# Down-projection weights dequantised inside the FFN, with the score tiles and norms of layer 1 reordered

**Trace summary.** The page is one execution under the profiler, slowest core; times in us unless marked ns, Lnnn a source line. Parts: engine busy times, 40 slices in busy tenths (PEclk is TensorE's granted clock), DMA queues, the critical chain, the costliest instruction groups (busy, mean ns, idle before and its releaser), DMA issues.

```text
span 4596.7 us, 76959 instructions
## 1 busy us (share of the span) xinstructions
PE 3623.5 (79%) x20241; PEld 1516.8 (33%) x20241; DVE 2912.7 (63%) x7144; ACT 2123.3 (46%) x4657; POOL 1939.9 (42%) x4116
## 2 busy tenths in 40 slices
PE   6867878888886637777777777777777777899998
PEld 3432222232233312333333333333333333344443
DVE  4656777777733448888888888888788885000001
ACT  0102333333331157777777777777777774000000
POOL 7777887778840034344344434434433431000000
PEclk8876787888797756767767767767767766999999
DMA  2233233232112210000000000000000000300003
GB/s 79 68 74 59 49 61 62 56 62 52 36 47 54 64 44 16 12 19 19 11 20 18 12 20 18 12 19 19 12 19 19 11 12 4 116 9 9 0 0 82
DMA packets 299877, 158.09 MB, mean 34 GB/s; under 512 B 235312, under 2 KB 256816, under 8 KB 299344
## 3 DMA queue, kind: packets, MB, share of 16 engines
q1 hardware_dynamic: 292176, 130.25, 12.9%
q0 software_dynamic: 7168, 22.03, 1.5%
HBM read 105.79 MB, written 45.61 MB: 33 GB/s over the span
## 4 chain that ended last, share of the span: by engine, by line
issue 23%; PE 21%; POOLq 11%; DVE 6%; POOL 5%; DVEq 2%; DMA 1%; ACT 1%; SPq 0%; ACTq 0%
PE banks L1663 8%; POOLq L854 5%; PE banks L1671 4%; PE banks L268 2%; PE banks L1599 2%; DVE top L968 2%; POOL pmove L837 1%; DVEq L955 1%; POOLq L838 1%; DVE y L1057 1%; POOL pgap L847 1%; POOLq L844 1%; POOL pflag L834 1%; POOLq L856 1%; POOLq L846 1%
## 5 line engine op out<-in xcount | busy, mean ns | idle before, releaser
L777 ACT ACTIVATE junk<-S,probe 128x256 bf16<-128x256 f32 (+6 forms) x1568 | 1277.1, 820 | 78.8 <-POOLq L895 58.1
L653 PE MATMUL banks<-K,Q 128*128 128x512 bf16 (+3 forms) x1472 | 585.2, 439 | 384.8 <-DVE S L921 212.9
L786 ACT ACTIVATE PT<-banks 128x512 f32<-128x512 f32 (+1 forms) x640 | 348.4, 545 | 402.5 <-PE banks L704 384.9
L1392 ACT ACTIVATE gPT<-banks 128x1024 f32<-128x1024 f32 x320 | 299.7, 937 | 499.9 <-PE banks L1310 352.9
L900 POOL TENSOR_TENSOR probe<-excess,cnt 128x7 f32<-128x7 f32 x192 | 40.0, 209 | 962.3 <-ACT junk L777 961.4
L960 DVE TENSOR_SCALAR_CACHE_REDUCE y<-S,probe 128x256 bf16<-128x256 f32 (+6 forms) x448 | 393.6, 878 | 47.3 <-issue 0.2
L1278 PE MATMUL banks<-gK,gQ 128*128 128x512 bf16 (+3 forms) x768 | 280.7, 394 | 179.3 <-DVE gmax L1435 130.8
L921 DVE TENSOR_SCALAR_CACHE_REDUCE S<-banks 128x640 f32<-128x640 f32 (+7 forms) x512 | 381.3, 751 | 55.7 <-PE banks L656 53.2
L1663 PE MATMUL banks<-ffn_x,w_gu 128*128 128x512 f32 x896 | 387.5, 595 | 12.1 <-DMA w_gu<-gate_up_weights 12.1
L968 DVE MAX8 top<-banks 128x8 f32<-128x256 f32 (+6 forms) x448 | 371.4, 829 | 29.7 <-issue 19.5
L720 PE MATMUL banks<-PT,V 128*32 128x128 f32 x4608 | 336.2, 339 | 57.4 <-ACT PT L786 35.1
(11 more groups left out here) (222 smaller groups left out, 6431.2 us busy)
## 6 DMA issues: line engine op xcount, KB each, us to landing
gQ<-qkT SPq DMA_DIRECT2D x128, 128.0 KB, 4.2
Q<-qkT SPq DMA_DIRECT2D x256, 64.0 KB, 2.1
qkT<-parts SPq DMA_DIRECT2D x96, 160.0 KB, 2.4
o<-attended SPq DMA_DIRECT2D x32, 256.0 KB, 3.0
K<-qkT SPq DMA_DIRECT2D x256, 32.0 KB, 2.0
gate_up_weights<-dq_res POOLq DMA_DIRECT2D x32, 224.0 KB, 2.3
w_gu<-gate_up_weights SPq DMA_DIRECT2D x14, 512.0 KB, 8.2
xin<-in_x SPq DMA_DIRECT2D x16, 256.0 KB, 2.8
```

What stands on the lines that cost most here:

```text
L653: mm = nc.tensor.matmul(ps[:, lo:hi], b["Q", k][:, r, j * P:(j + 1) * P], b["K", k][:, lo:hi], start=True, stop=not (diagonal or lacking i ...
L777: nc.scalar.activation(b["junk", (m + k) % 2][:, 0:width(j)], b["S", k % 2][:, r, x:x + width(j)], ACT.Sign, bias=b["probe", k % 2][:, r, ...
L786: nc.scalar.activation(b["PT", slot(s)][:, :, 0:wide], score_T(s)[:, :, 0:wide], ACT.Exp).then_inc(sem("p_ready_1"), 1)
L1392: nc.scalar.activation(b["PT", slot(s)][:, :, 0:wide], score_banks(s).rearrange("p a (h q) -> p (a h) q", h=2)[:, :, 0:wide], ACT.Exp).the ...
```

**Timings so far.**

- median of 3 runs: 4607.17 us (4603.09 to 4609.07)
- the profiled execution: its own time: 4598.39 us
- its span: 4596.7 us
- mean granted TensorE clock: 0.775 of full speed
- layer 0 attention: about 312 to 1337 us
- layer 1 projection: about 1416 to 1645 us
- layer 1 attention: about 1650 to 3905 us
- FFN: about 3905 to 4513 us
- busy: TensorE, VectorE, ScalarE, GpSimd: 79%, 63%, 46%, 42%

**Reference program.**

```python
xn = layernorm(x)
x = x + attn0(xn) + lora_moe0(xn)
xn = layernorm(x)
# layer 1 attention, head dim 16
draft = einsum('bhqd,bhkd->bhqk', qr, kr) + causal
mask  = 0 at the 128 largest of each row of draft, -max elsewhere, and causal
attn  = softmax(draft / sqrt(16) + mask) @ v @ Wo.T
# layer 1 FFN, M = 1792: codes of 4 bits, one absmax for 64 weights
Wg, Wu, Wd = (NF4_CODE[q].reshape(-1, 64) * absmax[:, None] for each)
h = silu(xn @ Wg.T) * (xn @ Wu.T)
x = x + attn + h @ Wd.T
```

**Patch.** Four things. The 294 dequantising steps leave layer 0's attention, and with them the store of the down weights to HBM and their reload: VectorE does them in the FFN, 11 after each product h of the first two token blocks, straight into the SBUF tile that TensorE reads. For that the FFN is reordered: gate and up of two token blocks, then down of both. In layer 1's attention score tiles 10 to 15 of the wave after next, which TensorE issued in its last step of a wave, come as 8 to 11 there, 12 and 13 after step 0 and 14 and 15 after step 1 of the next wave. The normalisation of the last query pair goes from behind VectorE's count into its middle. In the projection of layer 1 the squares of all 16 tiles are kept, and the sums over heads and their copy are done once at the end.

```diff
-                if l == 1:                       # project_tensor, in each tile
-                    pe.wait_ge(sem("squared_1"), CREDIT + i + 1)
-                    pe.wait_ge(sem("norms_kept_1"), CREDIT + i)
-                    for c in range(RB - 1):
-                        mm = nc.tensor.matmul(NORM_PS[:, c * 8:c * 8 + 8], b["sq", k][:, c, :], by_head[:, :], start=True, stop=True)
-                    mm.then_inc(sem("norms_done_1"), 1)
...
             over_tiles(pe, body)
+            if l == 1:
+                pe.wait_ge(sem("squared_1"), NT)
+                for i in range(NT):
+                    for c in range(RB - 1):
+                        mm = nc.tensor.matmul(NORM_PS[:, i // NB, c * 8:c * 8 + 8, i % NB], b["sq"][:, i, c, :], by_head[:, :],
+                                              start=True, stop=True)
+                mm.then_inc(sem("norms_done_1"), 1)
...
-                    act.wait_ge(sem("norms_done_1"), CREDIT + i + 1)
-                    nc.scalar.activation(norms[:, seq, :, bass.ds(pos, 1)].rearrange("p h a -> p (h a)"), NORM_PS,
-                                         ACT.Copy).then_inc(sem("norms_kept_1"), 1)
...
+            if l == 1:
+                act.wait_ge(sem("norms_done_1"), 1)
+                nc.scalar.activation(norms[:, :, :, :], NORM_PS, ACT.Copy)
...
-        STORES_AT = {NSTEP - 3: range(0, 4), NSTEP - 2: range(4, 10), NSTEP - 1: range(10, NTILE)}
+        STORES_AT = {NSTEP - 3: range(0, 4), NSTEP - 2: range(4, 8), NSTEP - 1: range(8, 12)}
+        LATE_STORES_AT = {0: range(12, 14), 1: range(14, NTILE)}
...
+                    if before and following and i in LATE_STORES_AT:
+                        for n in LATE_STORES_AT[i]:
+                            stored_scores(n, w + 1, (k + 1) % PAIR_BUFFERS, store_tile(w - 1))
...
-            def count4(w, k):
+            def count4(w, k, between):
...
+                    if j == 4:
+                        between()
...
                 if here:
-                    count4(w, two)
-                if not isinstance(w, int) or w >= 2:
+                    count4(w, two, lambda: long_before and normalise(3, w - 2, two))
+                elif long_before:
                     normalise(3, w - 2, two)
...
-                        for n in CHUNKS_AT[s]:                 # group_vector
-                            largest(n, u + 1)
-                            if down and n < DOWN_STEPS:
-                                down_step(n, u, k % 2)
+                        for n in CHUNKS_AT[s]:
+                            largest(n, u + 1)
...
             with pe.Fori(0, TB // 2) as t:                     # ffn_tensor
                 for k in range(2):
                     tb = t * 2 + k
...
+                for k in range(2):
+                    tb = t * 2 + k
+                    pe.wait_ge(sem("h_ready_f"), CREDIT + (tb + 1) * MC)
+                    for a in range(TW // P):
+                        pe.wait_ge(sem("down_added_f"), CREDIT + tb * (TW // P) + (a - 3))
+                        for m in range(MC):
+                            if a == 0:
+                                pe.wait_ge(sem("down_made"), m + 1)
+                            mm = nc.tensor.matmul(banks[:, 4 + a, :], b["h"][:, k, m, a * P:(a + 1) * P], b["wd"][:, m, :],
+                                                  start=(m == 0), stop=(m == MC - 1))
+                        mm.then_inc(sem("down_done_f"), 1)
...
+            for t in range(TB // 2):                           # ffn_vector
                 for k in range(2):
                     tb = t * 2 + k
                     for m in range(MC):
+                        v.wait_ge(sem("sil_ready_f"), CREDIT + tb * MC + (m + 1))
+                        v.wait_ge(sem("down_done_f"), CREDIT + (tb - 1) * (TW // P))
+                        dve.tensor_tensor(b["h"][:, k, m, :], banks[:, 2 + m % 2, :], b["sil", m % 2][:, :],
+                                          ALU.mult).then_inc(sem("h_ready_f"), 1)
+                        if t == 0:
+                            for at in range((k * MC + m) * DOWN_RATE, (k * MC + m + 1) * DOWN_RATE):
+                                if at < MC * DOWN_STEPS:
+                                    down_step(at // DOWN_STEPS, at % DOWN_STEPS)
```

More of the change, by code:

```diff
@@ L87 @@
 DOWN_STEPS = 21
+DOWN_RATE = 11
 TARGET = TOP - 3.4
@@ L101, in kernel_program @@
     w_d = nc.dram_tensor("gate_up_weights", [2, KC, P, M], F32, kind="Internal").ap()
-    wd_d = nc.dram_tensor("down_weights", [MC, P, D], F32, kind="Internal").ap()
     ctx = ExitStack()
@@ L183, in project_buffers @@
             if l == 1:
-                for k in range(2):
-                    b["sq", k] = sb(c, f"sq{k}", [P, RB, P], BF16)
+                b["sq"] = sb(c, "sq", [P, NT, RB, P], BF16)
             if l == 0:
@@ L203, in kernel_program @@
         ZT_PS = banks[0:NE * NR, 7, 0:P]
-        NORM_PS = banks[:, 6, 0:H]
+        NORM_PS = banks[:, 6, :].rearrange("p (s h j) -> p s h j", s=2, h=H)
         N_WEIGHTS = [9, 3]
@@ L257, in transpose_x @@
                 mm.then_inc(sem(f"x_transposed_{l}"), 1)
-            credit(pe, l, "x_transposed", "qkv_done", "gl_done", "r_transposed", "z_transposed", "up_done", "norms_done")
+            credit(pe, l, "x_transposed", "qkv_done", "gl_done", "r_transposed", "z_transposed", "up_done")
             pe.wait_ge(sem(f"weights_in_{l}"), 16 * N_WEIGHTS[l])
@@ L310, in copy_x @@
                 nc.scalar.activation(b["xT", k][:, :, :], TX_PS, ACT.Copy).then_inc(sem(f"xT_ready_{l}"), 1)
-            credit(act, l, "sd_ready", "xT_ready", "part1_ready", "zT_ready", "squared", "norms_kept")
+            credit(act, l, "sd_ready", "xT_ready", "part1_ready", "zT_ready")
             act.wait_ge(sem(f"consts_ready_{l}"), 1)
@@ L329, in body @@
                     act.wait_ge(sem("part1_ready_1"), CREDIT + i + 1)
-                    act.wait_ge(sem("norms_done_1"), CREDIT + i - 1)
-                    nc.scalar.activation(b["sq", k][:, 0:RB - 1], b["parts", k][:, 0, 0:RB - 1], ACT.Square)
-                    nc.scalar.activation(b["sq", k][:, RB - 1], b["parts", k][:, 0, RB - 1], ACT.Square,
+                    sq = b["sq"][:, bass.ds(i, 1)].rearrange("p a c n -> p (a c) n")
+                    nc.scalar.activation(sq[:, 0:RB - 1], b["parts", k][:, 0, 0:RB - 1], ACT.Square)
+                    nc.scalar.activation(sq[:, RB - 1], b["parts", k][:, 0, RB - 1], ACT.Square,
                                          accum_out=key_norms[:, seq, bass.ds(pos, 1)]).then_inc(sem("squared_1"), 1)
-                    act.wait_ge(sem("norms_done_1"), CREDIT + i + 1)
-                    nc.scalar.activation(norms[:, seq, :, bass.ds(pos, 1)].rearrange("p h a -> p (h a)"), NORM_PS,
-                                         ACT.Copy).then_inc(sem("norms_kept_1"), 1)
                 if l == 0:
@@ L1077, in turn @@
                 two, b2 = k % 2, (k - 1) % 2
+                long_before = not isinstance(w, int) or w >= 2
                 if here:
-                    count4(w, two)
-                if not isinstance(w, int) or w >= 2:
+                    count4(w, two, lambda: long_before and normalise(3, w - 2, two))
+                elif long_before:
                     normalise(3, w - 2, two)
@@ L1166, in group_buffers @@
             b["ones"] = sb(c, "gones", [P, P], BF16)
[L1167 to L1173, removed]
             return b
@@ L1219, in spread_max @@
                                   b["turned", half][3 * h:3 * h + 3, :]).then_inc(sem(f"nm_in{half}{k}_0"), 16)
[L1221 to L1233, removed]
             def store(u):
@@ L1238, in store @@
                 eng.dma_start(o_d[0][u].rearrange("(c p) d -> p c d", p=P), b["O", k][:, :, :]).then_inc(sem(f"o_out{k}_0"), 16)
-            credit_dma(eng, "o_out0_0", "o_out1_0", "down_out0", "down_out1")
+            credit_dma(eng, "o_out0_0", "o_out1_0")
             eng.wait_ge(sem("att_consts_0"), 1)
@@ L1248, in group_sync @@
                 load(u)
-            for c in range(2):
-                load_down(c)
             for u in range(UNITS):
[L1252 to L1255, removed]
                 if u + 1 < UNITS:
@@ L1265, in group_sync @@
                 eng.wait_ge(sem(f"o_out{k}_0"), ONE_DMA + 16 * UNITS // 2)
-                eng.wait_ge(sem(f"down_out{k}"), ONE_DMA + 16 * MC // 2)
         def group_tensor(pe, b):
@@ L1466, in normalise @@
                                   ALU.mult).then_inc(sem("o_normal_0"), 1)
[L1468 to L1498, removed]
             def unit(u, k, left):
-                down = not isinstance(u, int) or u < MC
                 for s in range(1, NSTEP + 1):
@@ L1629, in ffn_buffers @@
             b["wd"] = sb(c, "w_down", [P, MC, D])
-            b["h"] = sb(c, "h", [P, MC, TW])
+            b["h"] = sb(c, "h", [P, 2, MC, TW])
+            for k in range(2):
+                b["q", k] = sb(c, f"down_q{k}", [P, D], I32)
+            b["am"] = sb(c, "down_am", [P, D])
```

(61 more changed lines are left out.)

**Forecast.** VectorE was taken to limit layer 0's attention before the change, TensorE after it, and VectorE 27 FFN iterations. The terms -225 +60 -25 -5 sum to -195 us, giving 4412 us, range 4335 to 4480.

**Effect.** The edit saved 4.1% of the run time.

The changed kernel takes 4413.5 us (median of 4 runs, 4405.47 to 4421.55) against 4605.13 us before (median of 4 runs): a ratio of 0.9586, 95% interval 0.956 to 0.9612. Its profiled execution took 4419.81 us and spans 4418.3 us, at a mean granted TensorE clock of 0.827.

The account below looks back on a forecast made before the run.

Parts of the forecast that it names:

- Layer 0's attention, forecast -225: Layer 0's attention: without the dequantising steps up to 14 x 17.5 = 245 us go, then TensorE limits; counted as -225 us.
- a slower TensorE: Layer 0's attention: TensorE, then the limit, runs a little slower than in the late unit, so -225 instead of 245 us.
- FFN, forecast +60: FFN: VectorE limits 27 iterations at about 8.7 us against TensorE's 6.9, +50 us, and some 10 more for TensorE's clock.
- the clock: FFN: some 10 us more if the gaps lower TensorE's clock.
- Layer 1's projection, forecast -25: Layer 1's projection: TensorE no longer waits for the squares, 34.9 us go, some 10 come back; -25 us.
- The 10 us that were to come back as the batch at the end: Layer 1's projection: the batch at the end was to cost some 10 of the 34.9 us saved.
- Layer 1's attention, forecast -5: Layer 1's attention: VectorE's 41.1 us wait for score tiles may shrink, but the last four stand behind two value steps; -5 us.
- its slower case: Late tiles stall VectorE 6 us in each of 32 waves, layer 0 frees only 80 us, FFN loses 100: about 4,790 us.

**Why the time was forecast well, and three of its four terms were not.**

The main cause of the faster time is layer 0's attention. VectorE set its pace, since it had 21 dequantising steps of 512 elements between the row maxima of each of 14 units. With the steps gone its last store came 260.5 us earlier; with 19 of 21 steps left out of the old kernel, and all its loads and stores kept, 232.2 us earlier. So it is mostly VectorE's time, and not the new order of the FFN. Of the 28 us between the two, 20 lie in the first unit, where that kernel kept VectorE's wait for the first scales from HBM (17.7 us in the old trace); the two steps left in each unit account for some of the rest.

**Layer 0's attention, forecast -225, measured -260.** The price was read from the one unit of the old kernel that computed the next maxima and had no such steps: 44.6 us against 62.1. Units now come every 44.9 us, so that reading was right to 0.3 us, and from the first store to the 15th it gave 223 us. What the forecast took off for a slower TensorE did not come: the stretch's granted clock rose from 0.79 to 0.95, between the levels of 1.2 and 2.4 GHz, and the same matmuls (5632 weight loads in both) took 683 us of TensorE instead of 833. In the old stretch TensorE waited again and again for the maxima (145.8 us from 340 to 1210 us) and was busy 81% of the time; in the new one (340 to 1050 us) these waits are 41 us and it was busy 90%. Why the clock rose was not tested, and the busy share alone does not tell it: in layer 1's attention the clock rose from 0.70 to 0.75 while TensorE's busy share fell from 75% to 66%. The other part of the miss is the first unit, which gained 37.5 us where 17.5 had been counted; its 17.7 us wait for the first scales from HBM went with the steps, and with those loads kept and 19 of 21 steps left out it gained 17.6 us.

**FFN, forecast +60, measured +34.** The step durations taken from the undisturbed end of the old rows (0.69 and 0.43 us) were exactly those of the new place, and VectorE became the limit as said: 28 iterations took 8.4 us each ((3946.3 - 3710.7)/28), where 8.7 had been forecast. With 19 of 21 steps left out, the FFN was 42 us shorter. The terms that were too large are the clock (10 us were set aside; it stayed at 0.97 over these iterations, over which TensorE was busy 87% of the time) and the new order, which was counted as nothing and gave 8 us: in the old one TensorE waited four times 1.5 us for the last product h ahead of the down product, in the new one work of another token block stands between.

**Layer 1's projection, forecast -25, measured -26.** The wait for the squares fell from 34.9 us on TensorE's weight loads (28.5 us on its matmuls) to a single one of about 2 us. The 10 us that were to come back as the batch at the end did not: its 64 matmuls took 1.9 us. What came instead was not foreseen. GpSimd's dequantising, no longer hidden behind layer 0's attention, now overlapped this stretch (196 us busy, 6 before), VectorE's normalisation took 914 ns a tile for 547, and TensorE's waits for VectorE grew from 56.6 to 69.7 us. With the steps left out of the old kernel, which brings the same overlap without the new norms, this stage was 9 us longer. So the number was right (34.9 us less and some 9 back), but not for the reason given; that the overlap costs just 9 us with the new norms too is not shown.

**Layer 1's attention, forecast -5, measured +73.** This is the step that failed: the wait of VectorE for the late tiles, put at next to nothing. The forecast saw that the last four score tiles would stand behind two value products that wait for ScalarE, and priced it near zero, as if TensorE's slack would absorb it. It does not, because VectorE sets the pace of this stage and copies these tiles at the end of each wave: what it waits there is lost. In the old trace, from 1850 to 3760 us, VectorE was the busiest engine (82%) and its idle time ahead of instructions came to 216 us, TensorE's to 440. With the change its waits for score tiles grew by 61 us over 28 waves, and the stage by 73. With the tiles in their old slots and all else changed, the kernel took 4341.7 us instead of 4413.5, and the stage 68 us less. Two causes were found. The larger is the turn of TensorE's loop, whose body holds four waves: 3.1 us in which TensorE runs nothing. It used to come after all 16 tiles, when VectorE had its work at hand; the change put it between tiles 11 and 12, and VectorE waited 4.9 to 5.6 us at tile 12 once in four waves, where it waits there 0.7 us at most in the others. With the tiles kept ahead of the turn in that wave alone the stage was 39.7 us shorter (4374.8 us in all). The smaller is the second exponential, which stands on ScalarE behind two sign counts that wait for GpSimd: with it issued first VectorE's waits at tile 14 fell from 18.5 to 2.0 us. The stage was 20 us shorter, though the kernel's time (4398.1 us) differs by little more than its spread, and unchanged code of this stage took 20 us more in another kernel, so that this price is less certain. Together they make 60 of the 68 us, if they add; the two were not run together, and the rest may be the small waits of 0.3 to 0.7 us that tiles 8 and 12 now have (15 us over 28 waves). The turn of the loop was nowhere in the forecast; its slower case had 6 us for the late tiles in every wave, which is near what only each fourth wave has.

The normalisation moved into the count made no difference (4410.3 us with it put back; and with it moved but the tiles in their old slots the stage took 2269.9 us for 2265.5 before), although it takes 202 us of TensorE's waiting away over 28 waves (272.3 to 70.3 us): TensorE is not the limit there, and waits for VectorE a little later instead.

So the sum, 4412 us, came within 2 us of the median (and within 17 us of the difference of the two spans) by luck, because misses cancelled: 36 us too little gain in one stage and 26 us too much loss in another, against 78 us not foreseen in a third.

**What to carry to other kernels.**

Moving an engine's work to another stage pays if that engine sets the pace of the stage that the work leaves and has gaps where it goes (here 260 us gained, 42 us lost): read the limit of each from its own stretch, best from an iteration that happens to lack the work. Look also at what ran beside the stage that gets shorter: here GpSimd's work outlasted it and slowed the next one. Before moving an instruction past a loop's end in program order, look at who waits for it while the loop turns, and at everything in front of it in the queue that waits for a third engine. When a forecast of several terms comes out right, cut the traces at common marks all the same: here the best version leaves one part of the change out.

**What was not expected of the hardware.**

- The turn of TensorE's loop shows about 3 us without an instruction running, once in four waves (18.4 us in 6 turns before the change, 19.7 us in 6 after). The Trainium skill (Runtime: NRT & Kernel Launch, Instruction fetch mechanics) says that a taken branch to a page outside the present window makes the engine wait for a fetch. The trace agrees that TensorE has nothing to run there, but no run here shows what the time is spent on.
- The same step, two tensors of 128x512 in SBUF, took 691 to 1629 ns (median 1101) while GpSimd dequantised beside it and 691 to 694 ns in the FFN, where GpSimd was idle. The Trainium skill (SBUF — State Buffer, Who interferes with whom) says that a VectorE instruction with two SBUF inputs contends with a GpSimd instruction that reads SBUF. The two traces agree, though no run changed GpSimd's work alone. Work moved to where GpSimd is idle cost VectorE less: 295.7 us became 14 x 21 steps at about 0.62 us, 181 us. A step with a single tensor slowed beside GpSimd as well (median 576 ns, 427 in the FFN).
